# Feed-forward stage of a gated block: the rounding's constant in a PSUM bank, two banks for the first product

## The diff under test

The third `hid` bank is given up; the first product alternates between two, and waits for the chunk two before it. `magic` becomes a whole PSUM bank of 512 columns filled with the constant once; the rounding still reads its first column, broadcast. Nothing else of the rounding's instruction changes.

```diff
-        hid = [bank(f"hid{n}") for n in range(3)]
+        hid, magic = [bank("hid0"), bank("hid1")], bank("magic")
...
-        magic, level = sb("magic", [P, 1]), sb("level", [P, 1])
+        level = sb("level", [P, 1])
...
-                    reach(pe, tap_r, t * HC + (c - 2 if c >= 3 else (-1, 0, -2)[c]))
+                    reach(pe, tap_r, t * HC + (c - 1))
...
-                            last = nc.tensor.matmul(hid[c % 3][:, :], w1t[:, d, c * P:(c + 1) * P],
+                            last = nc.tensor.matmul(hid[c % 2][:, :], w1t[:, d, c * P:(c + 1) * P],
...
-                    nc.vector.scalar_tensor_tensor(out=dst, in0=hid[c % 3][:, :].rearrange("p (t k) -> p t k", k=P)[:, :, 1:P],
+                    nc.vector.scalar_tensor_tensor(out=dst, in0=hid[c % 2][:, :].rearrange("p (t k) -> p t k", k=P)[:, :, 1:P],
...
-                            src = hid[c % 3]
+                            src = hid[c % 2]
```

## The program it belongs to

```python
def act_quant(x):
    scale = 127.0 / jnp.clip(jnp.max(jnp.abs(x), axis=-1, keepdims=True), 1e-05)
    return jnp.clip(jnp.round(x * scale), -128, 127) / scale
...
h = bit_linear(x, w1)                      # 256 -> 1024, activations and weights quantised
h = depthwise_conv1d(h.transpose(0, 2, 1), conv_w, conv_b)    # 3 taps along the tokens
h = h.transpose(0, 2, 1)
h = jax.nn.silu(h)
return bit_linear(h, w2)                   # 1024 -> 256: h is rounded once more
```

## The kernel as it stood

| what | us |
|---|---|
| median of 3 runs | 2061.65 (2061.3 to 2066.81) |
| the profiled execution's own time | 2055.29 |
| its span | 2053.4 |
| busy over the whole span: PE, DVE, ACT, POOL | 1677.7, 1625.1, 1183.3, 910.7 |
| L862, first product (PE), 512 matmuls, mean of one | 0.420 |
| L1031 and L1034, ScalarE's two reads of a bank, mean of one | 0.772, 0.680 |
| L1072 and L1079, GpSimd's addition and multiplication, mean of one | 1.445, 1.472 |

### Profiler output for the unedited kernel

How to read it: one execution, slowest core, us unless ns; L and a number is a source line. 1 busy time by engine, 2 the same in 40 slices (tenths; PEclk the granted TensorE clock), 3 DMA queues, 4 the chain that set the end, 5 groups by cost and what they waited for, 6 DMA issues and landing times. The chain is left out here.

```text
span 2053.4 us, 53435 instructions
## 1 busy us (share of the span) xinstructions
PE 1677.7 (82%) x20186; PEld 1116.0 (54%) x20186; DVE 1625.1 (79%) x3019; ACT 1183.3 (58%) x1912; POOL 910.7 (44%) x933
## 2 busy tenths in 40 slices
PE   1899998267666666639999999995999999999998
PEld 1677777134444444426667666674555555555554
DVE  6899998468888898858778778786777777777775
ACT  2898998287777777428778777785222222222222
POOL 1455554058787788833333333332333233223322
PEclk9999999698999999869999999997999999999999
DMA  9000000100000000000011000000000000000000
GB/s 319 11 1 0 0 0 1 42 0 1 1 0 0 0 0 0 1 16 3 3 35 31 3 3 3 3 3 1 11 12 10 20 10 10 20 10 10 20 10 21
DMA packets 35965, 33.10 MB, mean 16 GB/s; under 512 B 5120, under 2 KB 35584, under 8 KB 35840
## 3 DMA queue, kind: packets, MB, share of 16 engines
q1 hardware_dynamic: 35552, 31.23, 4.9%
q10 hardware_dynamic: 288, 0.00, 0.0%
HBM read 22.84 MB, written 8.39 MB: 15 GB/s over the span
## 5 line engine op out<-in xcount | busy, mean ns | idle before, releaser
L1519 POOL TENSOR_TENSOR e_a_parts<-e_act,e_a_parts 128x512 f16<-128x512 f32 x128 | 156.3, 1221 | 404.8 <-ACT e_a_parts L1484 404.8
L633 ACT ACTIVATE a_exp<-a_score_t 128x1024 f32<-128x1024 f32 x256 | 262.3, 1025 | 115.5 <-PE a_score_t L444 114.7
L559 DVE TENSOR_REDUCE a_maxes<-a_score 128x8 f32<-128x1024 f32 x256 | 311.2, 1216 | 0.6 <-PE a_score L427 0.6
L1484 ACT ACTIVATE e_a_parts<-e_act 128x512 f16<-128x512 f32 x128 | 80.6, 629 | 356.6 <-DVE e_act L1319 356.6
L1072 POOL TENSOR_TENSOR b_hidden<-b_hidden,b_shifted 128x508 f32<-128x508 f32 x128 | 185.0, 1445 | 146.0 <-DVE b_hidden L925 146.0
L1193 PE MATMUL e_gate_ps<-e_n_turned,e_gate_t 128*128 128x512 f16 x768 | 188.1, 381 | 12.0 <-DVE e_act L1312 11.4
L1207 PE MATMUL e_out<-e_down_t,e_a_parts 128*128 128x256 f16 x1536 | 189.6, 273 | 1.8 <-POOL e_a_parts L1519 1.8
L1079 POOL TENSOR_TENSOR b_hidden<-b_hidden,b_scales 128x512 f32<-128x512 f32 x128 | 188.0, 1472 | 3.1 <-ACT b_scales L1054 3.1
L1312 DVE TENSOR_TENSOR e_act<-e_sig,e_gate_ps 128x512 f32<-128x512 f32 x128 | 87.8, 686 | 125.0 <-ACT e_sig L1480 121.5
L1193 PE MATMUL e_up_ps<-e_n_turned,e_up_t 128*128 128x512 f16 x768 | 186.7, 379 | 0.0
L691 POOL TENSOR_TENSOR a_split<-ctx,a_split 128x256 f16<-128x256 f16 (+1 forms) x64 | 42.9, 670 | 309.6 <-ACT a_split L650 309.6
(11 more groups left out here) (211 smaller groups left out, 4103.8 us busy)
## 6 DMA issues: line engine op xcount, KB each, us to landing
out<-x SPq DMA_DIRECT2D x16, 512.0 KB, 2.9
x<-in_x SPq DMA_DIRECT2D x3, 2048.0 KB, 16.9
ctx<-in_ctx SPq DMA_DIRECT2D x1, 4096.0 KB, 27.0
ctx<-in_ctx SPq DMA_DIRECT2D x1, 3072.0 KB, 16.6
b_raw<-in_L_ffn_w SPq DMA_DIRECT2D x2, 1024.0 KB, 7.3
x<-in_x SPq DMA_DIRECT2D x1, 1536.0 KB, 16.4
ctx<-in_ctx SPq DMA_DIRECT2D x1, 1024.0 KB, 13.6
ctx<-in_L_ffn_gate_proj SPq DMA_DIRECT2D x1, 1024.0 KB, 7.8
```

The lines of the kernel that those rows point to most:

```text
L559: nc.vector.tensor_reduce(maxes[:, p * PAIRS:(p + 1) * PAIRS], score[:, :].rearrange("p (h k) -> p h k", k=P), AX.X, ALU.max).then_inc(max ...
L633: nc.scalar.activation(exp32[:, u % 2, 2 * p:2 * p + 2, :], score_t[:, :].rearrange("p (g n) -> p g n", g=2), ACT.Exp, scale=DH ** -0.5 / ...
L1519: nc.gpsimd.tensor_tensor(a_parts[:, e % 2, 1, :], act3[:, e % 2, :], a_parts[:, e % 2, 0, :], ALU.subtract).then_inc(alo_ok, 1)
```

## Forecast, written ahead of the run

The prediction took VectorE, busy 413.9 of 484 us in the feed-forward stage, to set the pace. Its terms, 40 - 10 + 4 - 2, gave 32 us less: 2030 us, range 2010 to 2049.

## Measured

The kernel now needs 1.5% less time.

The changed kernel took 2032.58 us (median of 4, 2025.17 to 2042.05); the kernel before, measured beside it, 2061.48 (2058.08 to 2066.81). The ratio is 0.9849, 95% interval 0.9808 to 0.9890: faster by 31 us, give or take 8 (the medians alone lie 28.9 us apart). The forecast was 2030 us, range 2010 to 2049.

A forecast was written before the change was run, and what follows sets the result against it.

The forecast's parts named there:

- VectorE sets the pace, so what it sheds is mostly time: Feed-forward stage: VectorE is busy 413.9 of 484 us, so each microsecond it sheds is mostly a microsecond of the kernel.
- The timeline shows a rounding that ends one undisturbed rounding after GpSimd's addition: VectorE's rounding starting at 645.71 ends at 647.44, taken as held up by GpSimd's addition, which runs 645.64 to 646.90.
- The rounding falls to about 720 ns, 40 us: VectorE's rounding (L932) falls from a mean of 1037 to about 720 ns; over 128 roundings this saves 40 us.
- A quarter is lost to waits for ScalarE, 10 us: VectorE's waits for ScalarE before L925 (38.6 us) do not shrink and take about a quarter of the freed time, 10 us.
- Shorter waits for GpSimd, 4 us: GpSimd sheds up to 0.3 us per addition, shortening VectorE's waits for it (23.7 us) a little: 4 us gained.
- The third bank was hardly used, 2 us: First product's banks: reuse needs 3.2 us, VectorE is busy 6.5 us on two chunks; losing the third is charged 2 us.
- The exclusion holds only while VectorE reads both operands from SBUF: VectorE and GpSimd exclude each other only with both VectorE operands in SBUF; one in PSUM frees the rounding, as at L925.

## Afterwards

### Why the prediction was right

The main cause of the outcome: VectorE and GpSimd exclude each other while VectorE reads two operands from SBUF, and the rounding no longer does. Its 128 instructions took 1037 ns in the mean before and 680 after, 45.3 us less, on the engine that was busy for 413.5 of the stage's 483.5 us. With the operand in PSUM alone and all three banks kept, the ratio to the kernel before was 0.983, that of the whole change (0.983 and 0.985); with the two banks alone it was 0.999. The median of the rounding was 684 ns before and 677 after: it is not faster by itself, it is no longer held up. The Trainium skill states the rule ("SBUF — State Buffer", section "SBUF: two separate sides"): the port pair is an exclusive lock, held for a whole instruction, between a GpSimd operation and an operation of VectorE that runs in a mode with two ports, or has two SBUF inputs while the GpSimd operation reads SBUF (as both of GpSimd's do here); the loser waits. This case's trace agrees: an operation on four elements, two operands from SBUF, took 1.18 us and ended within 0.02 us of GpSimd's multiplication; with one of the operands moved to PSUM it took 0.16 us in the midst of one.

Point by point:

- *VectorE sets the pace, so what it sheds is mostly time.* Held for the rounding, not for everything on VectorE. A copy of 270 columns put on VectorE behind each rounding, which brought its busy time from 373 to 422 us, took 25 to 29 us of the gain away. New work on GpSimd, which gave it back all that it had shed (366 us busy, 324 in the changed kernel, 367 before), left the ratio at 0.985 and the stage 5 to 9 us longer, so GpSimd's own savings carried at most a small part of the gain. But 14.8 us taken off VectorE elsewhere, from the small operation named below, gained nothing.
- *The timeline shows a rounding that ends one undisturbed rounding after GpSimd's addition.* It ended 0.54 us after it, where an undisturbed one takes 0.68. The operation on four elements ended 0.02 us after the multiplication and takes 0.16 by itself. In both, 0.14 us of the operation's own time is not to be seen behind GpSimd's end; the reading of an exclusion stands.
- *The rounding falls to about 720 ns, 40 us.* It fell to 680, 45.3 us. The allowance for the PSUM read was not needed.
- *A quarter is lost to waits for ScalarE, 10 us.* VectorE's wait before the convolution's step (L925) grew by 10.3 us. The quarter was a guess, and that it came out so near is in part luck. What the sum lacked is L950, an operation on four elements with both operands in SBUF: it now comes a moment after GpSimd's multiplication has started instead of 0.2 us ahead of it, and took 12.9 us more. Two others that met GpSimd less took 4.0 us less (L997, the rounding of the stage's input) and 3.7 less (L959, a product on four elements). With L950's constant in PSUM too, those microseconds came off VectorE and nothing was gained (2029.5 against 2030.4 us): the wait before L925 took over 13.1 of 14.8 us. So the wait would have grown by more than 10 us had L950 not taken its place. It is called a wait for ScalarE because ScalarE's second read of the bank ends last; but ScalarE is busy for only 333 of the 448 us and itself waits 44.5 us for a scale from VectorE and 17.8 us for the first product.
- *Shorter waits for GpSimd, 4 us.* They fell from 23.7 to 17.6, 6.1 us. GpSimd's addition shed 0.18 us in the mean, where up to 0.3 was forecast, and its multiplication, which the sum left out, 0.15.
- *The third bank was hardly used, 2 us.* The cost is nothing measurable (0.9991, 0.9964 to 1.0019). The reason given, that a bank's cycle fits into VectorE's two chunks, is only half of it: TensorE does wait 24 us for a bank. With the two banks alone, TensorE waits 37 us less for ScalarE and VectorE at its next step and 13 us more before it turns the input, no longer in all, and VectorE, which sets the pace, hardly waits longer (39.5 against 38.6 us before L925).
- *The exclusion holds only while VectorE reads both operands from SBUF.* Here the step missed, with no effect on the sum. L997 has one operand in SBUF and both its constants in the instruction, yet takes part in it. Its durations in the kernel before say so already:

```profile
L997 DVE TENSOR_SCALAR b_centred<-b_centred x16: 694/1157/1445, 400.9 to 817.4; 128x1024 f32<-128x1024 f32 x16
```

In the timeline of the run with the extra copies (L1001 there, L1083 the multiplication) it starts 0.10 us after a multiplication, ends 0.55 us after its end, and takes 1.73 us, while its shortest is 0.694.

```profile
593.21 1.28 POOL L1083 TENSOR_TENSOR b_hidden<-b_hidden,b_scales 128x512 f32<-128x512 f32 x1
593.31 1.73 DVE L1001 TENSOR_SCALAR b_centred<-b_centred 128x1024 f32<-128x1024 f32 x1
```

Its 1024 columns took 0.694 us, the rounding's 512 took 0.68, so it does twice as many in the same time. The Trainium skill ("VectorE: DVE Perf Modes", section "Mode 2×_2P — use both read ports for one tensor") has both read ports stream one SBUF tensor in that mode, with two results a cycle; the trace agrees with the doubled rate. That a mode with two ports brings an operation into the exclusion is part of the Trainium skill's rule above; no run here took L997 out of it.

The sum was 32 us; 31 us were measured by the ratio (28.9 between the medians), 35.8 us in the stage of the two profiled executions. Its near fit rests on errors that offset each other: the rounding shed 5.3 us more than forecast, and 4.5 us of that came back in VectorE's other operations. What stays open is what limits the stage now. It is not VectorE's busy time alone, since 14.8 us less of it changed nothing; no run shortened the steps of ScalarE or TensorE that VectorE then waits for.

### What to carry to other kernels

Where GpSimd and VectorE share a stage, look for operations of VectorE whose duration has two values, and check whether both operands are in SBUF: a constant moved to PSUM took the operation out of the exclusion twice here, for 512 columns and for four. A constant in the instruction itself is no sure way out: L997 has both of its constants there and is still held up by GpSimd (0.69 to 1.45 us). Before giving up a buffer for it, ask where the producer waits next: a lead that only ended in another wait cost nothing measurable to lose here. After such a gain ask again what sets the pace, since the second repair of the same kind bought nothing here.

### What the runs showed of the hardware that was not expected

One program's time varied by 9 to 25 us from run to run (the changed kernel: 2025.17 to 2042.05, and 2020.26 to 2041.08 in its repeat). Between the profiled executions of different kernels a difference of that size arises ahead of the changed stage. The first product began at 408.5 us in the kernel before and at 429.5 in the run with both constants in PSUM, after the same attention stage. The waits view of TensorE's weight loads, from 44 to 395 us, in the latter:

```profile
PEld a_score L427 <- issue: 22.3, 17, 4.9
```

and in the kernel before:

```profile
PEld a_score L427 <- issue: 6.6, 9, 2.0
```

The pages of the profile count packets of instructions that go with it; first of the kernel before, then of that run:

```profile
q8 instruction: 103, 1.69, 0.3%
```

```profile
q8 instruction: 128, 2.10, 0.5%
```

Over the eight profiled executions the start of the first product rises, with small exceptions, with these packets: 103 packets and 408.5 us, 109 and 416.8, 110 and 415.7, 110 and 417.0, 111 and 414.1, 118 and 424.1, 122 and 422.2, 128 and 429.5. That instruction fetches hold TensorE up is the likely reading; it was not tested. Whether it makes up the spread of one program's runs is not shown either, since only the changed kernel was profiled twice (414.1 and 415.7 us). For an effect of some 10 us in this kernel the stage's own length in the trace is a second measure worth reading, with its own 4 us between those two executions.
